# Paired products for four groups: W1 and W0 - W1 in one matmul, the diagonal applied to the product

### Which function is being tuned?

```python
h0 = einsum('bnf,fg->bng', x, W[0]);  h1 = einsum('bnf,fg->bng', x, W[1])
m = adj > 0
A = softmax(where(m, e[0][cumsum(m.flat) - 1], -9e15), axis=1)
out = einsum('ij,bjg->big', A * eye, h0) + einsum('ij,bjg->big', A * (1 - eye), h1) + bias
return layernorm(x + out)          # over features
```

### What was edited?

Groups 7, 9, 11 and 13 are paired. Their transposes are split into `xt_hi` (ScalarE) and `xt_lo` (VectorE). Three f32r matmuls of 256 columns for each batch and row then give x W1 and x (W0 - W1) side by side, in two PSUM banks. The diagonal, summed into a column and divided by the row sums, is applied to the second half: for row 0 by VectorE, which writes it with x into `xb`, for row 1 by ScalarE into `diag_part`, which GpSimd joins to x. These groups have no scaling by `diag_row` and no matmul in `mix_diagonal`. The products' banks are a ring of three, and the units' banks three in place of four. In the units of the last group the diagonal's matmuls come ahead of those with `h_lo`. GpSimd makes `w_diff` later, along with the split pairs of weights; the bias and the edge parameters share a row, so two matmuls replace three.

```diff
+        PAIRED = (7, 9, 11, 13)
...
-        BANK = (3, 2, 0, 1)
+        BANK = (3, 2, 0)
+        RING = ps_h + [ps_h3]
...
             def copy_xt(g):
                 act.wait_ge(xt_done, g + 1)
-                act.activation(xt[:, g], ps_x[g % 2][:, :, :, :], ACT.Copy).then_inc(xt_ready, 1)
+                to = xt[:, g]
+                if g in PAIRED:
+                    k = PAIRED.index(g)
+                    to = xt_hi
+                    if k >= 1:
+                        act.wait_ge(h_done, PAIRED[k - 1] + 1)
+                act.activation(to[:, :, :, :], ps_x[g % 2][:, :, :, :], ACT.Copy).then_inc(xt_ready, 1)
...
# copy_h_hi, paired
+                for t in range(T):
+                    ins = act.activation(h_hi[:, q, t, half:half + 2, :], by_row(g, t)[:, :, 0, :], ACT.Copy)
+                ins.then_inc(h_hi_ok, 1)
+                act.wait_ge(diag_norm_ok, 1)
+                act.activation(diag_part[k][:, :, :], by_row(g, 1)[:, :, 1, :], ACT.Copy,
+                               scale=diag_norm[:, 1:2]).then_inc(diag_part_ok, 1)
...
# h_products, paired
+                pe.wait_ge(xt_lo_ok, k + 1)
+                pe.wait_ge(w_pair_ok, 4)
+                for t in range(T):
+                    for b in range(GB):
+                        out_b = by_row(g, t)[:, b, :, :].rearrange("p k f -> p (k f)")
+                        pe.matmul(out_b, xt_hi[:, b, t, :], w_pair_hi[:, :, :].rearrange("p k f -> p (k f)"),
+                                  start=True, stop=False, skip_group_check=True)
+                        pe.matmul(out_b, xt_hi[:, b, t, :], w_pair_lo[:, :, :].rearrange("p k f -> p (k f)"),
+                                  start=False, stop=False, skip_group_check=True)
+                        ins = pe.matmul(out_b, xt_lo[:, b, t, :], w_pair_hi[:, :, :].rearrange("p k f -> p (k f)"),
+                                        start=False, stop=True, skip_group_check=True)
                 ins.then_inc(h_done, 1)
...
# mix
-                if u >= 4:
-                    pe.wait_ge(summed, u - 3)
+                if u >= 3:
+                    pe.wait_ge(summed, u - 2)
...
                     if groups == NG and h is h_lo:
+                        mix_diagonal(u)
                         pe.wait_ge(last_lo_ok, 1)
...
# mix_diagonal
+                    if 2 * q + b // 2 in PAIRED:
+                        continue
...
# VectorE: split_h_lo, paired
+                for t in range(T):
+                    if t == 1:
+                        dve.wait_ge(diag_part_ok, PAIRED.index(g) + 1)
+                    dve.tensor_tensor(h_lo[:, q, t, half:half + 2, :], by_row(g, t)[:, :, 0, :],
+                                      h_hi[:, q, t, half:half + 2, :].bitcast(fp32), ALU.subtract)
+                dve.wait_ge(diag_norm_ok, 1)
+                dve.wait_ge(x_in[g], 16)
+                dve.scalar_tensor_tensor(xb[:, q, half:half + 2, 0, :], by_row(g, 0)[:, :, 1, :], diag_norm[:, 0:1],
+                                         xs[:, g, :, 0, :], ALU.mult, ALU.add).then_inc(h_lo_ok, 1)
+
+            def split_xt_lo(g):
+                k = PAIRED.index(g)
+                dve.wait_ge(xt_ready, g + 1)
+                dve.tensor_tensor(xt_lo[:, :, :, :], ps_x[g % 2][:, :, :, :], xt_hi[:, :, :, :].bitcast(fp32),
+                                  ALU.subtract).then_inc(xt_lo_ok, 1)
...
             for u in range(NU):
+                if T_AT.get(u) in PAIRED:
+                    split_xt_lo(T_AT[u])
                 add_residual(u)
...
# GpSimd
+            def join(g):
+                q, half, k = g // 2, 2 * (g % 2), PAIRED.index(g)
+                pool.wait_ge(x_in[g], 16)
+                pool.wait_ge(diag_part_ok, k + 1)
+                pool.tensor_tensor(xb[:, q, half:half + 2, 1, :], xs[:, g, :, 1, :], diag_part[k][:, :, :],
+                                   ALU.add).then_inc(joined, 1)
...
             for u in range(NU - 1):
+                if u in Z_AT and Z_AT[u] in PAIRED:
+                    join(Z_AT[u])
                 for g in ADD_AT.get(u, ()):
                     add_bias(g)
-                if u in Z_AT:
+                if u in Z_AT and Z_AT[u] not in PAIRED:
                     scale_by_diagonal(Z_AT[u])
```

More of the change, by code:

```diff
@@ L61, in gnn_resnorm_kernel @@
         w_diff = sb("w_diff", [P, F])
+        w_pair_hi = sb("w_pair_hi", [P, 2, F], f32r)
+        w_pair_lo = sb("w_pair_lo", [P, 2, F], f32r)
         bias_sb = sb("bias_sb", [P, 1, F])
-        bias_row = sb("bias_row", [1, F])
-        e_row = sb("e_row", [1, E])
+        row = sb("row", [1, E + F])
         e_neg = sb("e_neg", [P, 2])
@@ L101, in gnn_resnorm_kernel @@
         h_lo = sb("h_lo", [P, NQ, T, QB, F], f32r)
+        PAIRED = (7, 9, 11, 13)
+        xt_hi = sb("xt_hi", [P, GB, T, P], f32r)
+        xt_lo = sb("xt_lo", [P, GB, T, P], f32r)
+        diag_part = [sb(f"diag_part{k}", [P, GB, F]) for k in range(len(PAIRED))]
+        diag_col = sb("diag_col", [P, T])
+        diag_norm = sb("diag_norm", [P, T])
         h_last = sb("h_last", [P, T, GB, F])
@@ L141, in gnn_resnorm_kernel @@
         h_last_ok, last_lo_ok = sem("h_last_ok"), sem("last_lo_ok")
+        w_pair_ok, xt_lo_ok, diag_part_ok, joined = sem("w_pair_ok"), sem("xt_lo_ok"), sem("diag_part_ok"), sem("joined")
+        diag_col_ok, diag_norm_ok = sem("diag_col_ok"), sem("diag_norm_ok")
         biased, z_ready, mixed, summed = sem("biased"), sem("z_ready"), sem("mixed"), sem("summed")
@@ L167, in gnn_resnorm_kernel @@
         BY_POOL = (12, 13, 14, 15, 16)
-        BANK = (3, 2, 0, 1)
+        BANK = (3, 2, 0)
+        RING = ps_h + [ps_h3]
+        ring_of, ring_user = {}, [0, 1, 2]
+        slot = 0
+        for g in range(4, NG):
+            ring_of[g] = []
+            for _ in range(1 + (g in PAIRED)):
+                ring_of[g].append((slot % 3, ring_user[slot % 3]))
+                ring_user[slot % 3] = g
+                slot += 1
         def on_act(u):
@@ L178, in mix_bank, with h_banks, scaled, by_row @@
         def mix_bank(u):
-            return ps_o[BANK[u % 4]]
-        def h_bank(g):
+            return ps_o[BANK[u % 3]]
+        def h_banks(g):
             if g < 4:
-                return (ps_h + [ps_h3, ps_h4])[g], 0
-            return ps_h[g % 2], g - 3 if g < 6 else g - 1
+                return [(ps_h + [ps_h3, ps_h4])[g]]
+            return [RING[k] for k, _ in ring_of[g]]
+        def scaled(g):
+            return sum(v not in PAIRED for v in range(g + 1))
+        def by_row(g, t):
+            return h_banks(g)[t].rearrange("p t b f -> p (t b f)").rearrange("p (b k f) -> p b k f", b=GB, k=2)
         @block.sync
@@ L230, in _ @@
             pool.memset(eps_col[:, :], EPS).then_inc(eps_ok, 1)
-            pool.wait_ge(w_in, 16)
-            pool.tensor_tensor(w_diff[:, :], w_sb[:, 0, :], w_sb[:, 1, :], ALU.subtract).then_inc(w_diff_ok, 1)
             def add_bias(g):
                 q, half = g // 2, 2 * (g % 2)
+                if g in PAIRED:
+                    pool.wait_ge(h_lo_ok, g + 1)
+                    pool.wait_ge(joined, PAIRED.index(g) + 1)
+                    pool.tensor_tensor(xb[:, q, half:half + 2, :, :].rearrange("p b t f -> p (b t) f"),
+                                       xb[:, q, half:half + 2, :, :].rearrange("p b t f -> p (b t) f"),
+                                       bias_sb[:, :, :].broadcast_to([P, GB * T, F]), ALU.add).then_inc(biased, 1)
+                    return
                 if g < 2:
@@ L280, in _ @@
             add_bias(1)
+            pool.wait_ge(w_in, 16)
+            pool.tensor_tensor(w_diff[:, :], w_sb[:, 0, :], w_sb[:, 1, :], ALU.subtract).then_inc(w_diff_ok, 1)
+            pool.tensor_copy(w_pair_hi[:, 0, :], w_sb[:, 1, :]).then_inc(w_pair_ok, 1)
+            pool.wait_ge(w_diff_ok, 1)
+            pool.tensor_copy(w_pair_hi[:, 1, :], w_diff[:, :]).then_inc(w_pair_ok, 1)
+            pool.wait_ge(w_pair_ok, 2)
+            pool.tensor_tensor(w_pair_lo[:, 0, :], w_sb[:, 1, :], w_pair_hi[:, 0, :].bitcast(fp32), ALU.subtract).then_inc(w_pair_ok, 1)
+            pool.tensor_tensor(w_pair_lo[:, 1, :], w_diff[:, :], w_pair_hi[:, 1, :].bitcast(fp32), ALU.subtract).then_inc(w_pair_ok, 1)
             pool.wait_ge(diag_row_ok, 1)
@@ L298, in _ @@
         def _(act):
-            act.dma_start(e_row[:, :], e[0:1, :]).then_inc(e_in, 16)
-            act.dma_start(bias_row[:, :], bias.rearrange("(a f) -> a f", a=1)).then_inc(bias_in, 16)
+            act.dma_start(row[:, 0:E], e[0:1, :]).then_inc(e_in, 16)
+            act.dma_start(row[:, E:E + F], bias.rearrange("(a f) -> a f", a=1)).then_inc(bias_in, 16)
             def copy_xt(g):
                 act.wait_ge(xt_done, g + 1)
-                act.activation(xt[:, g], ps_x[g % 2][:, :, :, :], ACT.Copy).then_inc(xt_ready, 1)
+                to = xt[:, g]
+                if g in PAIRED:
+                    k = PAIRED.index(g)
[3 more added lines that the diff above has]
```

(77 more changed lines are left out.)

### What does the profiler show before the change?

The page is one execution under the profiler, slowest core; times in us unless marked ns, Lnnn a source line. Parts: engine busy times, 40 slices in busy tenths (PEclk is TensorE's granted clock), DMA queues, the critical chain, the costliest instruction groups (busy, mean ns, idle before and its releaser), DMA issues.

```text
span 72.0 us, 1478 instructions
## 1 busy us (share of the span) xinstructions
PE 65.3 (91%) x455; PEld 57.7 (80%) x455; DVE 52.5 (73%) x205; ACT 50.8 (71%) x120; POOL 52.3 (73%) x87
## 2 busy tenths in 40 slices
PE   3999999999999999999999999999999999989100
PEld 1339999899999999898989899898989989979000
DVE  1099789776395959759494979758797779997940
ACT  1535785899535984599988759599595927997730
POOL 5402019259999989699996959899798938698830
PEclk9999999999999999999999999999999999999995
DMA  0789999991000000800340061008003400070384
GB/s 0 258 245 315 309 339 365 349 335 43 0 0 0 0 5 0 291 14 0 118 174 0 0 236 60 0 0 284 17 0 134 158 0 0 5 291 0 138 304 141
DMA packets 9339, 8.87 MB, mean 123 GB/s; under 512 B 498, under 2 KB 9204, under 8 KB 9332
## 3 DMA queue, kind: packets, MB, share of 16 engines
q1 hardware_dynamic: 9184, 8.72, 36.0%
q10 hardware_dynamic: 148, 0.07, 0.3%
HBM read 4.59 MB, written 4.19 MB: 122 GB/s over the span
## 4 chain that ended last, share of the span: by engine, by line
PE 75%; DVE 7%; DMA 5%; POOL 4%; ACT 2%; issue 1%; SPq 1%; DVEq 0%; POOLq 0%
PE ps_o L432 28%; PE ps_o L441 18%; PE ps_h L407 16%; PE ps_x L397 9%; DMA xs<-in_x_dram 5%; DVE xb L573 2%; POOL h_lo L272 2%; POOL xt L247 2%; ACT ex L342 2%; DVE stats L580 1%; PE ps_o L487 1%; DVE neg_logit L552 1%; DVE neg_max L554 1%; PE ps_o L490 1%; DVE rstd L592 1%
## 5 line engine op out<-in xcount | busy, mean ns | idle before, releaser
L323 ACT ACTIVATE xb<-xb,shift,rstd 128x128 f32<-128x128 f32 x57 | 23.9, 484 | 4.0 <-POOL shift L258 3.1
L241 POOL TENSOR_TENSOR xb<-xs,bias_sb 128x512 f32<-128x512 f32 x16 | 20.4, 1285 | 4.3 <-DVE late L549 4.3
L247 POOL TENSOR_TENSOR xt<-xt,diag_row 128x512 f32<-128x512 f32 x16 | 20.3, 1276 | 2.0 <-ACT diag_row L348 2.0
L441 PE MATMUL ps_o<-w_diff,xt 128*128 128x128 f32 x128 | 17.2, 275 | 0.0
L573 DVE SCALAR_TENSOR_TENSOR xb<-ps_o,rinv,xb 128x512 f32<-128x512 f32 (+1 forms) x18 | 12.3, 686 | 5.9 <-PE ps_o L441 3.6
L441 PEld LDWEIGHTS ps_o<-w_diff,xt 128*128 128x128 f32 x128 | 15.8, 192 | 0.1
L407 PE MATMUL ps_h<-w_sb,xt 128*128 128x128 f32 x112 | 14.8, 275 | 0.0
L580 DVE BATCH_NORM_STATS2 stats<-xb 128x6 f32<-128x128 f32 x64 | 14.1, 280 | 0.2
L407 PEld LDWEIGHTS ps_h<-w_sb,xt 128*128 128x128 f32 x112 | 13.9, 192 | 0.3
L304 ACT ACTIVATE xt<-ps_x 128x512 f32<-128x512 f32 x16 | 9.4, 587 | 5.7 <-PE ps_x L397 5.6
L432 PE MATMUL ps_o<-h_hi,at_hi 128*128 128x512 f32 (+1 forms) x36 | 11.9, 411 | 0.0
(11 more groups left out here) (82 smaller groups left out, 57.8 us busy)
## 6 DMA issues: line engine op xcount, KB each, us to landing
xs<-in_x_dram SPq DMA_DIRECT2D x14, 256.0 KB, 6.0
out_dram<-xb SPq DMA_DIRECT2D x7, 512.0 KB, 2.9
xs<-in_x_dram SPq DMA_DIRECT2D x4, 128.0 KB, 3.5
adj_sb<-in_adj_dram SPq DMA_DIRECT2D x1, 256.0 KB, 2.8
out_dram<-xb SPq DMA_DIRECT2D x1, 256.0 KB, 2.2
w_sb<-in_L_gnn_W_dram SPq DMA_DIRECT2D x1, 128.0 KB, 3.6
out_dram<-xb SPq DMA_DIRECT2D x1, 128.0 KB, 2.0
out_dram<-xb ACTq DMA_DIRECT2D x1, 64.0 KB, 2.1
```

The source lines that it names most:

```text
L241: pool.tensor_tensor(xb[:, q, half:half + 2, :, :].rearrange("p b t f -> p (b t) f"), xs[:, g, :, :, :].rearrange("p b t f -> p (b t) f"), ...
L247: pool.tensor_tensor(xt[:, g, :, :, :].rearrange("p b t n -> p b (t n)"), xt[:, g, :, :, :].rearrange("p b t n -> p b (t n)"), diag_row[:, ...
L323: ins = act.activation(xb[:, q, b0 + b, t, :], xb[:, q, b0 + b, t, :], ACT.Identity, bias=shift[:, u, b:b + 1], scale=rstd[:, u, b:b + 1])
L441: ins = pe.matmul(mix_bank(u)[:, j, :], xt[:, 2 * q + b // 2, b % 2, t, :], w_diff[:, :], start=False, stop=True, skip_group_check=True)
```

### How long did it take before?

| | before |
|---|---|
| median of three runs | 73.81 us (73.53 to 74.2) |
| profiled execution: its own time, its span | 73.78 us, 72.0 us |
| TensorE busy (PE) | 65.3 us (91%) |
| VectorE busy (DVE) | 52.5 us (73%) |
| ScalarE busy (ACT) | 50.8 us (71%) |
| GpSimd busy (POOL) | 52.3 us (73%) |
| granted TensorE clock, mean | 0.986 |

### What was expected?

TensorE sets the pace before the change; with it VectorE falls behind, reaching the reciprocal about 1.6 us late. Less 0.45 us for the moved diagonal, the end comes 1.1 us later: 74.9 us, range 72.6 to 76.4.

### Faster or slower?

The edit cost 1.5% of the run time.

The changed kernel takes 75.18 us (median of six executions, 74.71 to 78.75) against 74.0 us for the kernel before in the same series: 1.0147 times as long, 95% interval 1.0097 to 1.0197, or 1.1 us more. Timed again in a second series it is 1.020 times as long (1.0146 to 1.0255). Some executions of either kernel are slow, 2 to 4 us longer (in the one of 78.75 us the first residual starts 4.0 us late); they count in the medians and highest times given here and are left out of every ratio.

What follows compares the result with a forecast made beforehand.

Steps and rivals of the forecast that it cites:

- Two terms near the end of the sum: VectorE reaching the reciprocal about 1.6 us late, and up to 0.45 us off the end for the moved diagonal products.
- TensorE's saving: In the four paired groups, 1.78 us of matmuls dropped and 1.39 us brought per group: about 1.6 us saved on TensorE.
- VectorE's additions: Per paired group, one more split, two half splits for one and a residual: 1.1 us with overlap, 4.5 us for four.
- The reserve: VectorE's waits for TensorE, second to fourteenth unit: about 3 us, nearly 1 us spent beforehand; square-root waits of 0.36 us excluded.
- The lag at the end of the units: VectorE falls behind TensorE and reaches the reciprocal, before at 61.57 us, about 1.6 us late; GpSimd's last work hangs on it.
- The tail: At the end, the last diagonal products move ahead of the wait for GpSimd's split, taking up to 0.45 us off.
- The way to the other side: VectorE's and ScalarE's waits absorb the new work; TensorE's 1.6 us and 0.3 us of the end gained: 71.9 us; faster 0.2.

### Why was the prediction right?

The forecast was 74.9 us and slower; the kernel takes 75.18 us, 1.0147 times the time before. The direction, the size and the main cause held. Two terms near the end of the sum were each off by about 0.4 us, and their errors cancelled: that the forecast came so close, 1.1 us more against 1.1 us measured, is luck in that part.

**The cause.** The pairing takes work from TensorE and gives some to VectorE, which had little to spare. With VectorE's two additions left out (the split of the transposes and the diagonal term of row 0) the changed kernel took 73.13 us, 2.0 us less. With work of that kind put on VectorE in the kernel before, its results read by nobody and nothing else changed, the time was 1.0192 times that of the kernel before; that work was somewhat dearer, 4.9 us against 4.1. With twelve matmuls (1.4 us) taken from TensorE in the changed kernel the time stayed at 75.1 us. With the changed kernel's list of paired groups empty, the stretch from the first residual (the addition with which VectorE takes up a unit's result) to the fourteenth was as before, 41.63 us against 41.62. So VectorE's work is the cause, and it is shown from both sides.

**TensorE's saving.** It was put at 1.6 us, with 0.116 us for a matmul of 256 columns. The paired product measured 1.42 us against 0.89 + 0.89 us, so 0.36 us a group, 1.4 us in all. In the forecast none of it reaches the end, and none does. The Trainium skill, in "FP8 and Floating Point Precision", section "TensorE Precision Notes", states that true FP32 takes four passes through the array. The trace fits that: 0.22 us for 128 columns in fp32, 0.12 us for 256 in the split format, so about 3.7 times as much for a column; three split matmuls in place of one fp32 save only a little.

**VectorE's additions.** They were put at 1.1 us for a paired group (4.4 us for four; the prediction wrote 4.5); by the starts in the timeline they are 1.0 us. The reserve was read rightly too. VectorE's waits for TensorE up to the fourteenth unit, put at about 3 us, were 3.2 us in six waits, and one of 1.0 us was left, in the third unit, where the first paired product makes TensorE itself 0.46 us later (0.5 us was forecast). The eleven waits for the square root stayed at 4.8 us. Those come from the order of a round, in which VectorE sends the variance to ScalarE and waits for the root, and the new work, which stands elsewhere in the round, did not fill them.

**The lag at the end of the units.** This term was too large: 1.6 us was predicted for the reciprocal before GpSimd's last scaling, and it came 1.18 us later (61.57 to 62.75 us). The prediction set 4 us of new work against waits of about 3 us, of which nearly 1 us was spent beforehand; as written these terms come to about 2 us, and the step from there to 1.6 us is not given. Between the first residual and the fourteenth VectorE's busy time rose by 3.5 us and its idle time fell by 2.3 us, which leaves 1.27 us (3.53 - 2.26).

**The tail.** This is the step that failed. The prediction took 0.45 us off the end for moving the last diagonal products ahead of GpSimd's split. The residual of the unit before last did gain: it came 0.61 us later than before, while the fourteenth's came 1.2 us later. But the end hangs on GpSimd, which after its last split goes from shift to normalisation with no wait that the trace shows. In the kernel before (GpSimd's timeline, the split and the last shift; then the wait of the queue of stores for GpSimd's last normalisation, us in total, times, longest):

```profile
63.34 1.42 POOL L272 TENSOR_TENSOR h_lo<-h_last,h_hi 128x256 fp32r<-128x256 f32 x2
...
68.41 0.20 POOL L258 TENSOR_TENSOR shift<-neg_mean,rstd 128x2 f32<-128x2 f32 x1
...
SPq L208 <- POOL xb L264: 0.6, 1, 0.6
```

and in the changed kernel:

```profile
64.38 1.44 POOL L316 TENSOR_TENSOR h_lo<-h_last,h_hi 128x256 fp32r<-128x256 f32 x2
...
69.46 0.20 POOL L302 TENSOR_TENSOR shift<-neg_mean,rstd 128x2 f32<-128x2 f32 x1
...
SPq L239 <- POOL xb L308: 0.7, 1, 0.7
```

The split starts 1.04 us later, the last shift 1.05 us, and the span ends 1.0 us later. So the delay passes through GpSimd unchanged, and the last but one of the stores waits for it in both. With the change made but no group paired, the stretch from the fourteenth residual to the end was 11.13 us against 11.18. The kernel before with work added on VectorE alone, where the diagonal is not moved, has its fourteenth residual at 62.02 us and ends at 73.0 us; the changed kernel has 62.03 and 73.0. So the moved diagonal is worth nothing that shows. That GpSimd's run of shifts is what holds the end is read from these traces and was not tried by a run that shortens it.

**The way to the other side.** The time for VectorE and ScalarE keeping pace was put at 71.9 us. With VectorE's additions gone and TensorE's and ScalarE's work kept it was still 73.13 us: behind the eighth unit VectorE no longer waits for TensorE, and a round of its own work with the wait for the root takes about 3 us. Even with nothing added, VectorE left TensorE less to gain than the prediction had it.

The Trainium skill, in "Perfetto Trace Analysis", section "Identifying the Most-Contended Engine", calls the engine of highest occupancy the one to optimise first, but warns that for TensorE the busy time of matmuls is no good measure of how close it is to its limit, and names that of the weight loads in its place. After the change TensorE's matmuls are busy 88% of the span, its weight loads 77% and VectorE 77%, and of the two engines only VectorE's work moved the time. So the warning fits; by the better measure the two are level, and it is the waits that tell them apart.

### What carries over to other kernels?

An engine that is busy 73% of the time may have a reserve of a few per cent only: count the waits that new work can fill (those for the engine that sets the pace) and leave out those that a round trip brings back in every round. Before moving work off the engine that sets the pace, put idle work of the same size, with its operands in the same memories, on the engine that would receive it; that gives a price for the move without building it. A gain ahead of one wait in the tail counts only if no other engine runs without gaps behind the same releaser.

### What did the runs show of the hardware that was not expected?

The instructions of 256 columns that were added on VectorE to the kernel before, and whose result nobody reads, have both their operands in SBUF. They took about 0.7 us three times out of four, where the change's own (one operand in PSUM) took 0.47 us each. Of VectorE's timeline and GpSimd's, in that kernel:

```profile
37.59 0.70 DVE L604 SCALAR_TENSOR_TENSOR spare<-xs,rinv 128x256 f32<-128x256 f32 x1
```

```profile
36.72 1.28 POOL L242 TENSOR_TENSOR xb<-xs,bias_sb 128x512 f32<-128x512 f32 x1
37.96 1.45 POOL L248 TENSOR_TENSOR xt<-xt,diag_row 128x512 f32<-128x512 f32 x1
```

VectorE's instruction is issued while GpSimd's addition runs and ends about 0.3 us behind it, and GpSimd's next one takes 1.45 us in place of 1.28. The fourth, of 0.47 us, started 0.1 us before GpSimd's addition ended, and GpSimd's next one took 1.56 us. The Trainium skill, in "SBUF — State Buffer", section "SBUF: two separate sides", says that a VectorE operation with two SBUF inputs and a GpSimd operation that reads SBUF take a shared pair of ports in turn, each for a whole instruction. The two timelines agree with that. The eight added instructions of that run cost VectorE 4.9 us by the starts in the timeline, against 4.1 us for the change's own work, which reads one operand from PSUM; how much of the difference is due to the ports was not measured by itself.
